# Two of four token quarters mixed in x's natural order, with the expert products placed earlier in the opening

**Profiler page.** One profiled execution on the slowest core, in us unless ns is written; L12 is line 12 of the kernel. 1 busy time (PEld: TensorE's weight loads), 2 busy tenths in 40 slices (PEclk: granted clock), 3 DMA queues, 4 the chain that ended last, 5 costly groups with the idle time before them and its releaser, 6 DMA issues.

```text
span 157.2 us, 6371 instructions
## 1 busy us (share of the span) xinstructions
PE 148.0 (94%) x2903; PEld 73.5 (47%) x2903; DVE 79.1 (50%) x130; ACT 70.6 (45%) x79; POOL 62.6 (40%) x69
## 2 busy tenths in 40 slices
PE   7998999999999999999999999999999999999910
PEld 6874645554455544555555555555533333333300
DVE  1152265555665566556767666685544333344410
ACT  3756433444444333344432444323456665444400
POOL 2714134444334334444233442102444565542240
PEclk9999999999999999999999999999999999999985
DMA  4564579534946984568776777331235444452130
GB/s 114 152 204 142 167 140 372 172 129 100 381 145 187 289 303 131 175 199 256 202 198 187 248 250 215 127 137 72 80 126 151 161 157 136 144 176 84 67 133 0
DMA packets 11098, 26.77 MB, mean 170 GB/s; under 512 B 1600, under 2 KB 4032, under 8 KB 11072
## 3 DMA queue, kind: packets, MB, share of 16 engines
q0 software_dynamic: 5632, 18.88, 38.9%
q1 hardware_dynamic: 5296, 7.48, 14.6%
q10 hardware_dynamic: 144, 0.00, 0.1%
HBM read 15.86 MB, written 10.49 MB: 168 GB/s over the span
## 4 chain that ended last, share of the span: by engine, by line
PE 91%; DMA 1%; DVE 1%; POOLq 1%; ACT 1%; POOL 1%; issue 1%; DVEq 0%
PE ps L588 35%; PE ps L611 33%; PE ps L559 7%; PE ps L537 7%; PE ps L514 2%; PE ps L434 2%; DMA cond<-packed 1%; PE ps L620 1%; PE ps L475 1%; POOLq L51 1%; ACT hid L317 1%; POOL out L261 1%; DVE g L410 0%; DVE t L376 0%; PE ps L439 0%
## 5 line engine op out<-in xcount | busy, mean ns | idle before, releaser
L317 ACT ACTIVATE hid<-ps 128x1024 f32<-128x1024 f32 x64 | 62.1, 1022 | 71.0 <-PE ps L588 71.0
L588 PE MATMUL ps<-t,up_w 64*64 64x512 f32 x512 | 61.0, 590 | 0.5 <-DVE t L376 0.5
L611 PE MATMUL ps<-hid,dn 64*64 64x512 f32 x480 | 58.9, 594 | 0.0
L261 POOL DMA_INDIRECT out<-g,idx x32 | 31.1, 971 | 68.7 <-DVE g L404 66.4
L404 DVE TENSOR_TENSOR g<-ps,g 128x512 f32<-128x512 f32 x60 | 41.3, 689 | 30.4 <-PE ps L611 29.9
L588 PEld LDWEIGHTS ps<-t,up_w 64*64 64x64 f32 x512 | 17.4, 134 | 22.7 <-issue 22.7
L362 DVE COPY xp<-ps 128x512 f32<-128x512 f32 x22 | 15.2, 692 | 21.7 <-PE ps L537 21.7
L611 PEld LDWEIGHTS ps<-hid,dn 64*64 64x64 f32 x480 | 14.8, 134 | 18.5 <-issue 9.7
L537 PEld LDWEIGHTS ps<-cond,g 64*64 64x64 f32 x768 | 15.9, 138 | 12.6 <-issue 12.5
L559 PEld LDWEIGHTS ps<-mix_w,xp 64*64 64x64 f32 x768 | 15.6, 135 | 12.8 <-issue 9.5
L376 DVE TENSOR_TENSOR t<-ps,mix_b 128x512 f32<-128x512 f32 x24 | 16.4, 682 | 5.3 <-PE ps L559 5.3
(11 more groups left out here) (47 smaller groups left out, 28.0 us busy)
## 6 DMA issues: line engine op xcount, KB each, us to landing
x_nat<-xn SPq DMA_DIRECT2D x2, 1024.0 KB, 5.4
t_dram<-t_nat SPq DMA_DIRECT2D x8, 256.0 KB, 3.5
mix_b<-bias_dram SPq DMA_DIRECT2D x3, 256.0 KB, 4.1
up_w<-up_l SPq DMA_DIRECT2D x1, 512.0 KB, 5.7
dn<-down_l SPq DMA_DIRECT2D x1, 512.0 KB, 7.5
out<-g,idx POOLq DMA_INDIRECT x32, 2.7
up_w<-up_l SPq DMA_DIRECT2D x2, 128.0 KB, 3.0
dn<-down_l SPq DMA_DIRECT2D x2, 128.0 KB, 3.4
```

What stands on the lines that cost most here:

```text
L261: pool.indirect_dma_start(out=out, out_offset=bass.IndirectOffsetOnAxis(ap=idx[:, c, q:q + 1], axis=0), in_=g[:, c, q, :], in_offset=None) ...
L317: nc.scalar.activation(hid[:, r % 2, c, :, :], ps[:, HB + 2 * c:HB + 2 * c + 2, :], ACT.Gelu).then_inc(s_gelu, 1)
L588: last = nc.tensor.matmul(ps[half(j), HB + 2 * n + e, :], up_w[half(e), c, n * P + j * DH:n * P + (j + 1) * DH], t[half(e), r % T_RING, :] ...
L611: last = nc.tensor.matmul(ps[half(e), YB + i, :], dn[half(i), c, e, n, :], hid[half(i), r % 2, n, e, :], start=(n == 0), stop=(n == MC - 1))
```

**Old kernel.**

| what | value |
|---|---|
| time, median of 3 | 158.43 us (158.09 to 158.69) |
| the profiled execution: its own time / its span | 159.08 us / 157.2 us |
| TensorE (PE) busy | 148.0 us, 94% |
| VectorE / ScalarE / GpSimd busy | 79.1 / 70.6 / 62.6 us |
| TensorE's granted clock, mean | 0.985 of full speed |
| DMA moved | 26.77 MB, 170 GB/s on average |
| chain that ended last: TensorE's share | 91% |
| of it up (L588) / down (L611) / mix (L559) / trans (L537) / natural (L514) | 35% / 33% / 7% / 7% / 2% |
| DMA from issue to landing: store of t_dram (256 KB) / scatter of a tile / load of x_nat (1024 KB) | 3.5 / 2.7 / 5.4 us (medians) |

**Reference program.**

```python
# conditioning: att over 8 experts, one 64x64 matrix and bias for each batch
h = gelu(embedding @ W0 + b0); h = gelu(h @ W1 + b1)
att = softmax(h @ W2 + b2)
agg_w = einsum('bk,koi->boi', att, weight[..., 0])
agg_b = att @ bias_k
mixed = einsum('boi,bih->boh', agg_w, x) + agg_b[:, :, None]
# feed-forward, head by head, on permuted features
t = mixed.reshape(b * l, Dm)[:, perm].reshape(b * l, h, d)
t = gelu(einsum('bhd,hdm->bhm', t, up))
t = einsum('bhm,hmd->bhd', t, down).reshape(b * l, h * d)
out = x + t[:, unperm]
```

**Modification.** The third quarter becomes natural too (tiles 16 to 31), and the natural mix begins in step 6 instead of 12. The natural rows are loaded in four pieces a quarter. In the opening the expert products for the other quarters come after trans(1) instead of after trans(2), and ScalarE takes them before the first gelu. The first three turned tiles are turned by transposes of 128 columns instead of products by 64. The warm-up products are 512 columns wide and fewer, with as many columns in all. Left out of the diff below is the declaration of semaphores.

```diff
 CHUNKS = D // P
 TILES = CHUNKS * QT
 HW = TW // 2
-NAT_Q = 3
+NAT_Q = 2
 TURNED = NAT_Q * CHUNKS
 NATURAL = TILES - TURNED
-NAT_STEP = 12
+NAT_STEP = 6
 T_RING, N_RING = 6, 4
 BQ = B // QT
 PAIRS = BQ // 2
...
         mix_b_row = sb("mix_b_row", [B, CH])
         bias_terms = sb("bias_terms", [P, BQ, CH])
         ones = sb("ones", [P, P])
-        busy = sb("busy", [P, P], mybir.dt.bfloat16)
+        busy = sb("busy", [P, TW], mybir.dt.bfloat16)
         mix_w = sb("mix_w", [P, B // 2, CH])
         mix_b = sb("mix_b", [P, TOK])
         bias_dram = nc.dram_tensor("bias_dram", (TOK,), f32, kind="Internal").ap()
...
             def load_x(q, h):
                 rows = xn[q * TW:(q + 1) * TW, :].rearrange("(a p) d -> p a d", p=P)
-                sp.dma_start(x_nat[:, q - NAT_Q, :, h * TW:(h + 1) * TW], rows[:, :, h * TW:(h + 1) * TW]
+                sp.dma_start(x_nat[:, q - NAT_Q, :, h * HW:(h + 1) * HW], rows[:, :, h * HW:(h + 1) * HW]
                              ).then_inc(s_x_nat[q][h], 16)
             def put_natural(n):
...
             load_dn(2)
             sp.wait_ge(s_bias_row, 1)
             sp.dma_start(bias_dram.rearrange("(b o) -> b o", o=CH), mix_b_row[:, :]).then_inc(s_bias_out, 16)
+            tile_upped(0)
+            load_x(2, 0)
             tile_upped(1)
             load_up(3)
             load_dn(3)
             sp.wait_ge(s_bias_out, 16)
+            load_bias(1)
             tile_upped(2)
-            load_bias(1)
+            load_x(2, 1)
+            tile_upped(3)
+            load_bias(2)
+            load_x(2, 2)
             tile_upped(5)
-            load_x(3, 0)
-            tile_upped(CHUNKS - 1)
-            load_bias(2)
-            tile_upped(CHUNKS)
-            load_x(3, 1)
-            tile_upped(CHUNKS + 1)
-            load_bias(3)
+            load_x(2, 3)
             for n in range(NATURAL):
                 put_natural(n)
+                if n in (2, 4, 6, 8):
+                    load_x(3, n // 2 - 1)
+                if n == 5:
+                    load_bias(3)
             sp.wait_ge(s_scattered, TILES * 16)
         @block.gpsimd
...
             act.wait_ge(s_trans, 2)
             nc.scalar.activation(xp[:, 1, :, :], ps[:, HB + 2:HB + 4, 0:HALF], ACT.Copy).then_inc(s_xp, 1)
-            def take_rest():
-
-                act.wait_ge(s_aggb, 1)
-                nc.scalar.activation(mix_b_row[:, :], ps[0:B, YB, 2 * REST:2 * REST + CH], ACT.Copy).then_inc(s_bias_row, 1)
-                for bank in range(2):
-                    act.wait_ge(s_aggw, 2 + bank)
-                    nc.scalar.activation(
-                        mix_w[:, PAIRS:QT * PAIRS, bank * 32:(bank + 1) * 32].rearrange("p a (n o) -> p n a o", n=2),
-                        aggregated_rest(slice(0, P), bank), ACT.Copy).then_inc(s_mixw, 1)
+            for bank in range(2):
+                act.wait_ge(s_aggw, 2 + bank)
+                nc.scalar.activation(
+                    mix_w[:, PAIRS:QT * PAIRS, bank * 32:(bank + 1) * 32].rearrange("p a (n o) -> p n a o", n=2),
+                    aggregated_rest(slice(0, P), bank), ACT.Copy).then_inc(s_mixw, 1)
+            nc.scalar.activation(mix_b_row[:, :], ps[0:B, YB, 2 * REST:2 * REST + CH], ACT.Copy).then_inc(s_bias_row, 1)
             for r in range(TILES):
                 for c in range(MC):
...
                         act.wait_ge(s_down, r - 1)
                     nc.scalar.activation(hid[:, r % 2, c, :, :], ps[:, HB + 2 * c:HB + 2 * c + 2, :],
                                          ACT.Gelu).then_inc(s_gelu, 1)
-                if r == 0:
-                    take_rest()
         @block.vector
         def _(dve):
...
                 if not 0 <= r < TILES - 2:
                     return
                 if i == 0:
+                    if r // CHUNKS == 2:
+                        dve.wait_ge(s_gathered_last[r % CHUNKS], 16)
                     dve.wait_ge(s_down, r + 1)
                 else:
                     dve.wait_ge(s_final, 2 * r + 1)
...
         @block.tensor
         def _(pe):
-            def keep_busy(n):
-
-                for _ in range(n):
-                    nc.tensor.matmul(ps[:, YB + 1, 0:P], busy[:, :], busy[:, :], start=True, stop=True)
+            def keep_busy(*widths):
+
+                for w in widths:
+                    nc.tensor.matmul(ps[:, YB + 1, 0:w], busy[:, 0:P], busy[:, 0:w], start=True, stop=True)
             pe.wait_ge(s_busy, 1)
-            keep_busy(16)
+            keep_busy(TW, TW, TW, TW)
             pe.wait_ge(s_first, 16)
             nc.tensor.matmul(ps[:, HB, 0:B], cond[:, C_W0:C_W0 + HID], cond[:, C_EMB:C_EMB + B],
                              start=True, stop=True).then_inc(s_cmm, 1)
-            keep_busy(6)
+            keep_busy(TW, HW)
             pe.wait_ge(s_cond, 16)
             pe.wait_ge(s_cact, 1)
             nc.tensor.matmul(ps[:, HB, 64:64 + B], cond[:, C_W1:C_W1 + HID], h1[:, :],
                              start=True, stop=True).then_inc(s_cmm, 1)
-            keep_busy(5)
+            keep_busy(TW, P)
             pe.wait_ge(s_cact, 2)
             nc.tensor.matmul(ps[0:B, HB, 128:128 + K], h2[:, :], cond[:, C_W2:C_W2 + K],
                              start=True, stop=True).then_inc(s_cmm, 1)
-            keep_busy(18)
+            keep_busy(TW, TW, TW, TW, HW)
             def aggregate_first():
...
             def aggregate_rest():
                 pe.wait_ge(s_sel, 2)
-                pe.wait_ge(s_mixw, 1)
                 pe.wait_ge(s_att_t, 1)
+                pe.wait_ge(s_mixb[0], 1)
                 nc.tensor.matmul(ps[0:B, YB, 2 * REST:2 * REST + CH], att_t[half(0), :], cond[half(0), C_BK:C_BK + CH],
-                                 start=True, stop=True).then_inc(s_aggb, 1)
-                pe.wait_ge(s_bias_row, 1)
-                pe.wait_ge(s_mixb[0], 1)
+                                 start=True, stop=True)
                 for n in range(OB):
                     for odd in range(2):
                         last = nc.tensor.matmul(
...
                 if n is None:
                     return
                 q, m = NAT_Q + n // CHUNKS, n % CHUNKS
-                if m % 4 == 0:
-                    pe.wait_ge(s_x_nat[q][m // 4], 16)
+                if m % 2 == 0:
+                    pe.wait_ge(s_x_nat[q][m // 2], 16)
                 if n == 0:
                     pe.wait_ge(s_mixw, 3)
                 else:
...
                     pe.wait_ge(s_xp, r)
                 for a in range(PAIRS):
                     for i in range(2):
+                        if r < 3:
+                            last = nc.tensor.transpose(ps[:, bank + i, a * DH:(a + 1) * DH],
+                                                       g[half(i), c, q, 2 * a * CH:(2 * a + 2) * CH],
+                                                       cond[half(i), C_ID + i * DH:C_ID + (i + 1) * DH])
+                            continue
                         for j in range(2):
                             last = nc.tensor.matmul(ps[half(j), bank + i, a * DH:(a + 1) * DH],
                                                     g[half(i), c, q, (2 * a + j) * CH:(2 * a + j + 1) * CH],
...
                     if r == lo:
                         pe.wait_ge(s_dn[k], 16)
                 if r == 0:
-                    pe.wait_ge(s_mixw, 3)
+                    pe.wait_ge(s_bias_row, 1)
                 if r >= 1:
                     pe.wait_ge(s_final, 2 * r)
                 for n in range(MC):
...
             bias_first()
             mix(0)
             trans(1)
+            aggregate_rest()
+            mix(1)
             up(0, 0)
-            mix(1)
+            trans(2)
             up(0, 1)
-            trans(2)
-            aggregate_rest()
             for r in range(1, TILES - 1):
                 mix(r + 1)
                 up(r, 0)
```

More of the change, by code:

```diff
@@ L97, in adaln_ffn @@
         s_sel = sem("s_sel")
-        s_att_t, s_aggb, s_bias_row, s_bias_out = sem("s_att_t"), sem("s_aggb"), sem("s_bias_row"), sem("s_bias_out")
+        s_att_t, s_bias_row, s_bias_out = sem("s_att_t"), sem("s_bias_row"), sem("s_bias_out")
         s_aggw, s_mixw = sem("s_aggw"), sem("s_mixw")
@@ L105, in adaln_ffn @@
         s_scattered = sem("s_scattered")
-        s_x_nat = [[sem(f"s_x_nat{q}{h}") for h in range(2)] for q in range(QT)]
+        s_x_nat = [[sem(f"s_x_nat{q}{h}") for h in range(4)] for q in range(QT)]
         s_nat, s_t_nat = sem("s_nat"), sem("s_t_nat")
```

**Predicted.** TensorE, busy 94% of the span, was taken to bound the kernel. 158.4 - 3.7 (products) - 1.7 (opening) + 1.0 (stalls) = 154.0 us; range 152.2 to 156.6.

**After the run.** Slower: a run takes 2.3% more time than it did.

| what | before | changed |
|---|---|---|
| time, median | 158.56 us (158.09 to 158.87) | 162.12 us (161.38 to 162.97) |
| ratio, 95% interval | | 1.0229 (1.017 to 1.0287) |
| profiled execution: its own time / its span | 159.08 / 157.2 us | 162.97 / 161.1 us |
| mean granted clock of TensorE there | 0.985 | 0.974 |
| DMA moved; packets | 26.77 MB; 11,098 | 33.01 MB; 16,055 |

The kernel became slower by 3.6 us, by 1.7 to 2.9%.

What follows compares the result with a forecast made beforehand.

Steps and rivals of the forecast that it cites:

- Eight tiles without turn and mix, and with a natural mix, give 3.7 us: Steady stretch, TensorE's chain: eight tiles lose a turn and a mix, gain a natural mix, 0.46 us each; 3.7 us less.
- The opening gives 1.7 us: Opening: expert products moved into the wait for the first tile, plus transposes and wider warm-up products; 1.7 us less, estimated.
- The round trip of tile 16 takes 8.4 us of 9.1 us: From quarter 2's last natural mix in step 13 to step 16: DRAM trip about 8.4 us, with 9.1 us available.
- The gathers of the last half of x make it a little over 9 us, and 1.0 us of stalls covers that: Same queue as tile 16's round trip: these gathers lengthen it to over 9 us; 1.0 us of stalls allowed.
- Tile 24 comes half a microsecond late: Tile 24's round trip: the two steps in between have no mix, 7.8 us, so it comes half a microsecond late.
- The strongest way to the other side: Stores, t gathers, scatters and last x gathers crowd the queue; eight tiles from 16 each about 1 us late; slower 0.06.

**Why the prediction was wrong.**

The forecast was 154.0 us, faster: 3.7 us less for products saved, 1.7 less in the opening, 1.0 more for stalls. The kernel took 162.12 us, 1.0229 times as long as before. **The main cause of the slowdown is the round trip through DRAM of the third quarter, which begins too late: tiles 16 and 17 are not there when TensorE wants them.** With the natural mix begun two steps earlier nothing waits for a tile, and the kernel took 159.52 us, 1.0019 times as long as before (0.9974 to 1.0063). That the forecast gain didn't come even then has a second cause, gaps in TensorE's products of 3.4 us in that kernel's trace.

- *Eight tiles without turn and mix, and with a natural mix, give 3.7 us.* This work was saved, each part still taking 0.46 us in the rows. But TensorE's chain gave it back in waiting, gaps and half speed. It isn't shown as a gain in time by any run: the best kernel with two natural quarters, in which four of the eight loads of natural rows were left out as well, took 0.9889 of the time before, and the opening alone 0.9896.
- *The opening gives 1.7 us.* Right within the noise: the opening alone took 0.9896 of the time before (0.9817 to 0.9976), 1.65 us less; the mix of tile 2 begins 1.96 us earlier in the changed kernel's trace, 0.66 us earlier in that of the opening alone.
- *The round trip of tile 16 takes 8.4 us of 9.1 us.* Here the forecast failed first. From the end of the natural mix to the up that uses it 11.0 us passed. The store landed after 4.7 us and not 3.4, GpSimd began the gather 0.7 us later, and the gather landed 4.7 us after its issue, with natural rows, stores and gathers in flight together (the DMA engines were 94% busy from 74 to 78 us). The durations were taken from a stretch with other traffic. The gather's was misread besides: 2.7 us is the landing of a scatter, where the gathers of mixed tiles took 3.4 us before, and a landing counts from the issue, so that the 0.98 us of issue was counted twice. These two nearly cancel.
- *The gathers of the last half of x make it a little over 9 us, and 1.0 us of stalls covers that.* This is the term that was mis-sized: 1.0 us was allowed, and 5.0 us were lost in the profiled execution, 3.0 of them waiting. The forecast looked at tile 16 alone. Tile 16 cost 0.8 us, but GpSimd, which had stood 6.18 us in order behind that quarter's last store, then had a scatter and a 512 KB gather to issue before the gather of tile 17, which landed in 7.28 us. TensorE waited 2.27 us more, and its clock fell: the next up took 3.49 us for 1.72. The fall is in this execution only; the other three, without it, were still 2.8 to 3.8 us slower than the median before. With the gathers of x moved four steps up, the longest landing fell to 4.2 us, this wait and the slow up were gone, and the kernel took 160.99 us.
- *Tile 24 comes half a microsecond late.* It didn't: there was no wait at it. Its store landed in 2.9 us and its gather in 3.4 us; by then the natural loads and the gathers of x are over.
- *The strongest way to the other side: crowded transfers make each of the eight tiles from 16 a microsecond late, 160 us.* Crowding is what came, in another shape: not eight tiles by one microsecond each, but two tiles, the second with the clock's fall behind it. It was given 6 chances in 100.
- *What the forecast did not have at all:* TensorE's products stopping where no semaphore stops them. In the kernel begun two steps earlier such gaps took 3.4 us between 22 and 52 us. They stand in all five traces read here with two natural quarters and in neither of the two with one. With four of the eight natural loads left out 0.5 us were left, but two of the gaps that went had stood ahead of those loads, so the loads aren't shown to be the cause. Loading the same bytes in runs of 2 KB instead of 1 KB left 3.9 us and 161.53 us, and in the changed kernel the same took 164.29 us, so the size of the packets isn't it.

What the gaps are can be read from the traces. The queue of instructions moved 0.33 MB in 20 packets in the changed kernel, 16 KB each, and TensorE has 5212 instructions there (products, weight loads and those of its sequencer): one packet for about 256. In the kernel before it was 23 packets for 5935. Counted in the order of time, all 21 gaps ahead of 80 us in the five traces begin, to within one instruction, behind number 705 or a multiple of 256 further on, and each ends 1.1 to 1.6 us after such a packet has ended. In the kernel begun two steps earlier one packet shows in the half microsecond from 42.0 us and the next only in that from 49.5 us, and the gap of 1.47 us ends at 51.85 us. So in the gaps TensorE waits for its next instructions. The Trainium skill, "Runtime: NRT & Kernel Launch", section "Instruction fetch mechanics", says that instructions come in blocks of 16 KiB by a DMA queue of their own and that the cost is "mostly hidden"; the size agrees with the rows, and in these traces the cost wasn't hidden.

Why the packets come late is inferred, not shown. Up to 80 us, a packet begins 0.9 us in the median after TensorE passes one of these places in the two traces with one natural quarter, and 1.9 to 2.5 us in those with two, which fits a transfer standing behind data. But the engines were 98% busy from 40 to 44 us in the kernel before, too, without a gap; no run changed the instructions alone, and the runs that changed the natural loads don't tell which transfers a packet stands behind.

What is left open besides: the kernel with four of the eight loads left out still took 157.59 us, above 154. In its trace the up of the last tile begins at 142.00 us, 2.6 us earlier than before, where 5.7 us should have been won. Some 2 us are lost up to the mix of tile 15, 0.54 us of it in one gap, and about 1 us behind it in steps that are up to 0.23 us longer; another 0.7 us goes behind the last up.

**What to carry to other kernels.**

A trip through DRAM must be timed with the traffic that the change puts beside it, not with landings read from a quieter stretch, and for the first tiles in a row, not the first alone: one in-order queue that waits for a store holds up all that stands behind it, and then issues it in one burst. Where TensorE bounds the time, a late tile can bring half speed with it, here 1.77 us on top of 2.27 us of waiting, in one execution of four. When a change adds bytes, look for gaps of TensorE that no semaphore explains, and count its instructions up to each: gaps at a fixed spacing in instructions point to the transfer of the instructions themselves.

**What was not expected of the hardware.**

- After 2.27 us without work TensorE's granted clock was 0.64 and then 0.51 in the next two stretches of 2 us, and an up took 3.49 us for 1.72; after a wait of 1.3 us (the gathers of x moved up) the granted clock stayed at 1.00, and the next up took 1.95 us, as an up did behind a gap of 0.09 us (the natural mix begun two steps earlier). The Trainium skill, "TensorE: Matmul & The Clock Gate", section "HAM oscillation — how this bites in real kernels", tells of waits for a DMA after which the products run at half rate; the trace agrees.
- TensorE stopped for up to 1.74 us inside a run of products, with no semaphore in the way. The 21 such gaps ahead of 80 us lie at multiples of 256 of its instructions from one place on, and TensorE went on 1.1 to 1.6 us after a packet of instructions had ended.
- The traces with two natural quarters are 13.2 us long from the beginning of the last tile's up to the end of the span, those with one 12.5 to 12.6 us. No run tells why.
